# Expert layers in eight blocks of one sequence, POOL masking of the turned scores, and an inverse root by Newton steps

## The diff under test

Each expert block now holds one sequence (256 tokens), so there are eight blocks, four in each layer, and a UP step takes one PSUM bank in place of two. The `hide_t` matmuls go away; in their place POOL runs one affine select on each `prob` tile after the exponential, which writes 0 where the key lies after the query, and O waits for it. The per-head norm's inverse root, a `pow` on POOL, becomes a start value from the bits of the number (two operations on VectorE) and three Newton steps of four operations each on POOL. The gate's results have a buffer for each block. All lists of steps are new; of each list only a stretch is shown.

```diff
-FT = 2 * S
+FIRST = (Run(0, 1), Run(1, 1), Run(2, 1), Run(3, 1))
+SECOND = (Run(0, 1), Run(1, 1), Run(2, 1), Run(3, 1))
+RUNS = FIRST + SECOND
+MOST = max(run.seqs for run in RUNS)
+FT = MOST * S
...
 PLANS = {
     "PE": """
...
-9, OT 1 0, T 2 5, S 3 10, T 2 6, S 3 11, T 2 7, T 2 8, OP 1 0, NM 3 0, O 2 1, T 2 9, T 2 10, T 2 11, O 2 2, O 2 3,
+FXT 4 0, NM 2 0, NT 1 0, UP 4 0, UP 4 1, UP 4 2, UP 4 3, S 3 0, S 3 1, UP 4 4, S
+3 2, S 3 3, T 2 0, S 3 4, T 2 1, S 3 5, T 2 2, S 3 6, T 2 3, S 3 7, S 3 8, FG 4 0, S 3 9, O 2 0, T 2 4, S 3 10, T 2 5,
+S 3 11, T 2 6, V 3 0, T 2 7, T 2 8, NM 3 0, O 2 1, OT 1 0, T 2 9, T 2 10, T 2 11, DN 4 0, DN 4 1, O 2 2, O 2 3, T 3 0,
...
     "POOL": """
...
+max low 0 0, rotate 2 0, rotate 2 1, left 2 0, hide 0 0, hide 0 1, hide 0 2, hide 0 3, hide 0 4, hide 0 5, LN rstd 3
+0, hide 0 6, hide 0 7, hide 0 8, left 2 1, hide 0 9, hide 0 10, hide 0 11, low 2 0, low 2 1, max low 1 0, streams 0 0,
...
+                def hide_future(s, u):
+                    wait(pool, prob_ready, UNITS["T"] * s + u + 1)
+                    p = prob[:, u % NP]
+                    if u % 3 == 2:
+                        p, pattern = p.rearrange("k (m q) -> k m q", q=P), [[0, 8], [1, P]]
+                    else:
+                        p, pattern = p.rearrange("k (m q) -> k m q", q=S)[:, :, 0:P], [[0, 4], [1, P]]
+                    nc.gpsimd.affine_select(out=p, in_=p, compare_op=ALU.is_ge, fill=0.0, base=0, pattern=pattern,
+                                            channel_multiplier=-1).then_inc(prob_masked, 1)
...
                 def rms(s):
                     wait(pool, norm_step, NORM * (s + 1))
-                    nc.gpsimd.tensor_tensor(rrms[:], ms_eps[:], minus_halves[:], ALU.pow).then_inc(rrms_ready, 1)
+                    guess = ms_bits[:].bitcast(F32)
+                    square, left = newton[:, 0], newton[:, 1]
+                    for n in range(NEWTON):
+                        y = guess if n == 0 else rrms[:]
+                        done = 4 * (NEWTON * s + n)
+                        wait(pool, newton_step, done)
+                        nc.gpsimd.tensor_tensor(square, y, y, ALU.mult).then_inc(newton_step, 1)
+                        wait(pool, newton_step, done + 1)
+                        nc.gpsimd.tensor_tensor(left, square, ms_eps[:], ALU.mult).then_inc(newton_step, 1)
+                        wait(pool, newton_step, done + 2)
+                        nc.gpsimd.tensor_scalar(left, left, -0.5, 1.5, ALU.mult, ALU.add).then_inc(newton_step, 1)
+                        wait(pool, newton_step, done + 3)
+                        nc.gpsimd.tensor_tensor(rrms[:], left, y, ALU.mult).then_inc(newton_step, 1)
...
                     for j in range(heads):
                         for x in range(2):
-                            mm(out[:, x, j], kd[tile[x], k, h0 + j, b * P:(b + 1) * P],
-                               qs[tile[x], k, h0 + j, b * P:S], start=(j == 0), stop=False)
-                    for half in range(2):
-                        for x in range(2):
-                            last = mm(out[:, x, :, half * TILE:(half + 1) * TILE], eye[tile[x], half],
-                                      hide_t[tile[x], 0:heads], start=False, stop=(half == 1))
+                            last = mm(out[:, x, j], kd[tile[x], k, h0 + j, b * P:(b + 1) * P],
+                                      qs[tile[x], k, h0 + j, b * P:S], start=(j == 0), stop=(j == heads - 1))
                     return last
 
                 def weigh(s, g, buf):
 
-                    wait(te, prob_ready, UNITS["T"] * s + 3 * g + 3)
+                    wait(te, prob_masked, UNITS["T"] * s + 3 * g + 3)
...
+                        nc.vector.tensor_scalar(ms_bits[:], ms_eps[:].bitcast(U32), 1, None,
+                                                ALU.logical_shift_right).then_inc(norm_step, 1)
+                        wait(dve, norm_step, NORM * i + 5)
+                        nc.vector.tensor_scalar(ms_bits[:], ms_bits[:], -1.0, ROOT_GUESS, ALU.mult, ALU.add).then_inc(norm_step, 1)
```

More of the change, by code:

```diff
@@ L42 @@
 E, EH = 8, 256
-FT = 2 * S
+Run = namedtuple("Run", "first seqs")
+FIRST = (Run(0, 1), Run(1, 1), Run(2, 1), Run(3, 1))
+SECOND = (Run(0, 1), Run(1, 1), Run(2, 1), Run(3, 1))
+RUNS = FIRST + SECOND
+LAYER = len(FIRST)
+BLOCKS = len(RUNS)
+MOST = max(run.seqs for run in RUNS)
+FT = MOST * S
 FTT = FT // P
-LAYER = T // FT
-BLOCKS = 2 * LAYER
 HC = E * EH // P
@@ L66 @@
 VC = 16
-NORM = 4
+NORM = 6
+NEWTON = 3
+ROOT_GUESS = float(0x5F3759DF)
 GROUPS = 4
@@ L83 @@
[L83 to L87, removed]
@@ new lines @@
+0, UP 0 7, UP 1 0, UP 1 1, UP 1 2, UP 1 3, DN 0 4, DN 0 5, DN 0 6, DN 0 7, UP 1 4, UP 1 5, UP 1 6, FXT 2 0, DN 1 0, DN
+1 1, DN 1 2, DN 1 3, DN 1 4, UP 1 7, DN 1 5, FG 2 0, UP 2 0, XT 0 0, DN 1 6, DN 1 7, QK 0 0, QK 0 1, V 0 0, UP 2 1, UP
+2 2, FXT 3 0, XT 1 0, UP 2 3, UP 2 4, DN 2 0, DN 2 1, FG 3 0, DN 2 2, UP 2 5, QK 1 0, QK 1 1, UP 2 6, UP 2 7, S 0 0, S
+0 1, S 0 2, DN 2 3, DN 2 4, S 0 3, DN 2 5, V 1 0, S 0 4, S 0 5, DN 2 6, DN 2 7, S 0 6, UP 3 0, UP 3 1, S 0 7, S 0 8, S
+0 9, UP 3 2, UP 3 3, UP 3 4, XT 2 0, S 0 10, S 0 11, S 1 0, QK 2 0, NM 0 0, UP 3 5, QK 2 1, UP 3 6, UP 3 7, DN 3 0, DN
@@ new lines @@
+3 1, DN 3 2, DN 3 3, T 0 0, DN 3 4, T 0 1, DN 3 5, T 0 2, S 1 1, S 1 2, S 1 3, T 0 3, DN 3 6, T 0 4, DN 3 7, S 1 4, T
+0 5, T 0 6, O 0 0, S 1 5, T 0 7, O 0 1, T 0 8, T 0 9, S 1 6, T 0 10, S 1 7, T 0 11, S 1 8, S 1 9, S 1 10, S 1 11, O 0
+2, O 0 3, NM 1 0, NT 0 0, XT 3 0, V 2 0, QK 3 0, QK 3 1, T 1 0, T 1 1, S 2 0, T 1 2, S 2 1, T 1 3, S 2 2, T 1 4, S 2
+3, S 2 4, T 1 5, O 1 0, OT 0 0, T 1 6, T 1 7, S 2 5, S 2 6, O 1 1, T 1 8, S 2 7, T 1 9, OP 0 0, T 1 10, T 1 11, S 2 8,
+S 2 9, O 1 2, S 2 10, S 2 11, O 1 3, FXT 4 0, NM 2 0, NT 1 0, UP 4 0, UP 4 1, UP 4 2, UP 4 3, S 3 0, S 3 1, UP 4 4, S
@@ L96 @@
[L96 to L100, removed]
@@ new lines @@
+0, DN 0 6, F gate 1 1, DN 0 7, F gate 1 2, F shift 3 0, F gate 1 3, LN stats 0 0, F gate 1 4, F gate 1 5, FXT 2 0, F
+gate 1 6, DN 1 0, DN 1 1, LN shift 0 0, DN 1 2, FG 2 0, DN 1 3, DN 1 4, XT 0 0, DN 1 5, DN 1 6, DN 1 7, LN stats 1 0,
+QK 0 0, LN shift 1 0, QK 0 1, F gate 2 0, V 0 0, F gate 2 1, F gate 2 2, XT 1 0, FXT 3 0, F gate 2 3, F gate 2 4, F
+gate 2 5, F gate 2 6, FG 3 0, DN 2 0, DN 2 1, DN 2 2, QK 1 0, QK 1 1, S 0 0, S 0 1, DN 2 3, S 0 2, S 0 3, DN 2 4, V 1
+0, DN 2 5, S 0 4, DN 2 6, S 0 5, S 0 6, DN 2 7, LN stats 2 0, S 0 7, LN shift 2 0, S 0 8, S 0 9, XT 2 0, S 0 10, S 0
@@ new lines @@
+11, F gate 3 0, S 1 0, max left 0 0, F gate 3 1, QK 2 0, F gate 3 2, F gate 3 3, QK 2 1, F gate 3 4, F gate 3 5, F
+gate 3 6, DN 3 0, DN 3 1, DN 3 2, DN 3 3, DN 3 4, DN 3 5, S 1 1, S 1 2, S 1 3, DN 3 6, S 1 4, DN 3 7, LN stats 3 0, S
+1 5, S 1 6, S 1 7, S 1 8, S 1 9, LN shift 3 0, S 1 10, S 1 11, max left 1 0, NT 0 0, XT 3 0, V 2 0, ms 0 0, QK 3 0, QK
+3 1, S 2 0, S 2 1, S 2 2, S 2 3, S 2 4, S 2 5, S 2 6, S 2 7, OP 0 0, F stats 4 0, S 2 8, S 2 9, F shift 4 0, S 2 10, S
+2 11, FXT 4 0, max left 2 0, NT 1 0, ms 1 0, S 3 0, S 3 1, S 3 2, S 3 3, S 3 4, S 3 5, S 3 6, S 3 7, S 3 8, S 3 9, FG
@@ new lines @@
+4 0, S 3 10, S 3 11, F gate 4 0, F gate 4 1, max left 3 0, V 3 0, F gate 4 2, F gate 4 3, F gate 4 4, F gate 4 5, F
+gate 4 6, DN 4 0, DN 4 1, OP 1 0, F stats 5 0, NT 2 0, F shift 5 0, DN 4 2, DN 4 3, ms 2 0, FXT 5 0, FG 5 0, DN 4 4,
+DN 4 5, F gate 5 0, F gate 5 1, F gate 5 2, F gate 5 3, DN 4 6, OP 2 0, NT 3 0, F stats 6 0, DN 4 7, ms 3 0, F gate 5
+4, F gate 5 5, F gate 5 6, F shift 6 0, DN 5 0, DN 5 1, DN 5 2, DN 5 3, FXT 6 0, DN 5 4, DN 5 5, DN 5 6, DN 5 7, FG 6
+0, OP 3 0, F stats 7 0, F shift 7 0, F gate 6 0, F gate 6 1, F gate 6 2, F gate 6 3, F gate 6 4, F gate 6 5, F gate 6
@@ new lines @@
+exp 1 0, lambda 0 0, UP 1 3, UP 1 4, F normalise 3 0, UP 1 5, FXT 2 0, UP 1 6, normalise 0 0, UP 1 7, XT 0 0, F exp 2
+0, UP 2 0, normalise 1 0, high 0 0, UP 2 1, FXT 3 0, XT 1 0, high 0 1, mid 0 0, UP 2 2, mid 0 1, UP 2 3, UP 2 4, UP 2
+5, UP 2 6, UP 2 7, high 1 0, mid 1 0, high 1 1, mid 1 1, F exp 3 0, UP 3 0, UP 3 1, UP 3 2, normalise 2 0, XT 2 0, UP
+3 3, UP 3 4, NM 0 0, max mid 0 0, UP 3 5, UP 3 6, UP 3 7, high 2 0, T 0 0, T 0 1, T 0 2, high 2 1, T 0 3, T 0 4, T 0
+5, T 0 6, T 0 7, O 0 0, O 0 1, T 0 8, T 0 9, T 0 10, T 0 11, normalise 3 0, mid 2 0, mid 2 1, O 0 2, O 0 3, NM 1 0,
@@ new lines @@
+max mid 1 0, XT 3 0, T 1 0, T 1 1, T 1 2, T 1 3, T 1 4, T 1 5, O 1 0, OT 0 0, T 1 6, T 1 7, high 3 0, O 1 1, T 1 8, T
+1 9, T 1 10, T 1 11, high 3 1, mid 3 0, F normalise 4 0, mid 3 1, O 1 2, O 1 3, FXT 4 0, NM 2 0, max mid 2 0, UP 4 0,
+UP 4 1, UP 4 2, UP 4 3, UP 4 4, T 2 0, T 2 1, T 2 2, T 2 3, O 2 0, T 2 4, F exp 4 0, T 2 5, T 2 6, T 2 7, NM 3 0, T 2
+8, max mid 3 0, O 2 1, OT 1 0, T 2 9, T 2 10, T 2 11, O 2 2, O 2 3, T 3 0, T 3 1, T 3 2, T 3 3, T 3 4, F normalise 5
+0, T 3 5, T 3 6, O 3 0, FXT 5 0, T 3 7, T 3 8, O 3 1, T 3 9, T 3 10, F exp 5 0, T 3 11, UP 4 5, O 3 2, UP 4 6, UP 4 7,
@@ L129 @@
```

(76 more changed lines are left out.)

148 lines of the change are left out of this document (68 added, 80 removed).

## The computation

```python
x = x + 0.5 * ffn(layernorm(x))      # 32 sequences x 256 tokens x 128
x = x + attn(layernorm(x))
x = x + 0.5 * ffn(layernorm(x))      # the same weights again

def attn(x):                         # 16 heads, two score maps (s1, s2) of width 8 each
    s1 = einsum(q1, k1) * scale;  s2 = einsum(q2, k2) * scale
    s1 = where(causal, neg, s1);  s2 = where(causal, neg, s2)
    out = (softmax(s1) - lam * softmax(s2)) @ v
    out = out * rsqrt(mean(out * out) + 1e-6) * head_norm_w * (1 - LAMBDA_INIT)
    return out @ Wo.T + bo

def ffn(x):                          # 8 experts of width 256, the best 2 of each token count
    score = sigmoid(x @ gate_w.T + bias)
    comb  = top-2 of score over their sum, 0 elsewhere
    return sum over e of comb[e] * (silu(x @ w1[e].T) @ w2[e].T)
```

## Baseline

| | |
|---|---|
| time before, median of 3 | 243.61 us (243.37 to 244.6) |
| profiled execution, slowest core (core 6) | span 252.7 us, granted clock 0.866 |
| profiled execution, core 3 | span 239.1 us, granted clock 0.975 |
| TensorE matmuls busy on core 6 | 226.0 us, 2352 instructions |
| VectorE busy | 162.0 us |
| ScalarE busy | 125.8 us |
| POOL busy | 84.0 us |
| matmuls of the turned mask (`hide_t`) | x192, 17.7 us |

### Its profile

How to read it: one execution, slowest core, us unless ns; L and a number is a source line. 1 busy time by engine, 2 the same in 40 slices (tenths; PEclk the granted TensorE clock), 3 DMA queues, 4 the chain that set the end, 5 groups by cost and what they waited for, 6 DMA issues and landing times.

```text
span 252.7 us, 6047 instructions; the slowest of 8 cores (239.1 to 252.7 us)
## 1 busy us (share of the span) xinstructions
PE 226.0 (89%) x2352; PEld 188.2 (74%) x2352; DVE 162.0 (64%) x488; ACT 125.8 (50%) x176; POOL 84.0 (33%) x87
## 2 busy tenths in 40 slices
PE   0399999889986999989998967999999999999993
PEld 0388899688865997667866656766667899988993
DVE  3278866478799699974749998862224334542763
ACT  2745811647440129466778314688886413339310
POOL 2004930286122011027589539220760490000000
PEclk9999999998887788888888885788888888999998
DMA  4894001036036000003601710000000000010001
GB/s 87 179 337 36 3 24 28 3 84 171 2 81 169 1 16 3 3 13 93 162 28 47 205 32 9 0 12 10 3 0 4 0 0 3 0 41 3 1 3 41
DMA packets 13456, 12.23 MB, mean 48 GB/s; under 512 B 1782, under 2 KB 12104, under 8 KB 13384
## 3 DMA queue, kind: packets, MB, share of 16 engines
q1 hardware_dynamic: 13428, 11.84, 18.2%
HBM read 4.30 MB, written 0.75 MB: 20 GB/s over the span
## 4 chain that ended last, share of the span: by engine, by line
PE 74%; DVE 7%; POOL 7%; DMA 4%; issue 4%; ACT 2%; SPq 1%; DVEq 0%; POOLq 0%
PE psum_ps L922 63%; PE psum_ps L1015 8%; DVE nmax_sb L889 4%; DMA prob_sb<-w 3%; PE psum_ps L926 3%; POOL rrms_sb L564 2%; DVE turned_sb L869 2%; ACT prob_sb L667 2%; POOL qk_sb L595 1%; DMA qs_sb<-max_rows 1%; POOL parts_sb L602 1%; POOL qk_sb L599 1%; DMA max_rows<-nmax_t_sb 1%; PE psum_ps L1059 0%; DVE xs_sb L767 0%
## 5 line engine op out<-in xcount | busy, mean ns | idle before, releaser
L922 PE MATMUL psum_ps<-w_sb,h_sb 128*128 128x128 f32 x512 | 65.2, 292 | 0.6 <-DVE nmax_sb L889 0.6
L922 PEld LDWEIGHTS psum_ps<-w_sb,h_sb 128*128 128x128 f32 x512 | 64.5, 208 | 1.6 <-DVE nmax_sb L889 0.8
L889 DVE TENSOR_REDUCE nmax_sb<-psum_ps 128x4 f32<-128x1024 f32 (+1 forms) x48 | 56.2, 1218 | 7.1 <-PE psum_ps L922 6.8
L667 ACT ACTIVATE prob_sb<-psum_ps 128x1024 f32<-128x1024 f32 x48 | 46.9, 1023 | 17.6 <-PE psum_ps L922 17.2
L659 ACT ACTIVATE h_sb<-psum_ps 128x1024 f32<-128x1024 f32 x32 | 32.6, 1024 | 39.5 <-PE psum_ps L922 39.4
L767 DVE SCALAR_TENSOR_TENSOR xs_sb<-psum_ps,comb_sb,xs_sb 128x128 f32<-128x128 f32 x128 | 36.0, 344 | 16.4 <-PE psum_ps L922 15.9
L1015 PE MATMUL psum_ps<-prob_sb,v_sb 128*32 128x128 f32 (+1 forms) x512 | 28.4, 373 | 0.6 <-issue 0.4
L922 PE MATMUL psum_ps<-f_xt_high_sb,w_high_sb 128*128 128x512 f32 x64 | 28.4, 444 | 0.0
L922 PE MATMUL psum_ps<-f_xt_low_sb,w_high_sb 128*128 128x512 f32 x64 | 27.2, 425 | 0.0
L922 PE MATMUL psum_ps<-f_xt_high_sb,w_low_sb 128*128 128x512 f32 x64 | 27.1, 423 | 0.0
L922 PE MATMUL psum_ps<-qs_sb,kd_sb 64*128 64x256 bf16 (+1 forms) x256 | 21.4, 278 | 4.5 <-DMA qs_sb<-max_rows 3.5
(11 more groups left out here) (132 smaller groups left out, 312.9 us busy)
## 6 DMA issues: line engine op xcount, KB each, us to landing
qs_sb<-parts_sb SPq DMA_DIRECT2D x24, 128.0 KB, 2.4
kd_sb<-parts_sb SPq DMA_DIRECT2D x24, 128.0 KB, 2.4
prob_sb<-w SPq DMA_DIRECT2D x4, 256.0 KB, 7.2
w_sb<-w SPq DMA_DIRECT2D x4, 256.0 KB, 8.4
xs_sb<-x SPq DMA_DIRECT2D x2, 256.0 KB, 5.8
prob_sb<-wqk SPq DMA_DIRECT2D x1, 512.0 KB, 8.5
out<-xs_sb SPq DMA_DIRECT2D x2, 256.0 KB, 2.5
rope_sb<-rope SPq DMA_DIRECT2D x1, 256.0 KB, 7.0
```

Of the source, the lines that this page charges most:

```text
L667: nc.scalar.activation(prob[:, u % NP], got, ACT.Exp, scale=SCALE).then_inc(prob_ready, 1)
L889: nc.vector.tensor_reduce(nmax[:, b, :, h0:h0 + 512 // width], got.rearrange("p (s h k) -> p s h k", s=2, k=width), AX.X, ALU.max, negate= ...
L922: return nc.tensor.matmul(out, lhs, rhs, start=start, stop=stop)
```

## Forecast, written ahead of the run

The prediction took TensorE's list to bound the kernel. Its sum was 243.6 - 10 (mask) + 10 (UP) - 2 (start and end) - 5 (gaps) - 1 (root) = 236, rounded up to 237.5 us, range 229 to 246.

## Measured

The kernel now needs 0.6% more time.

Over 22 runs each, the changed kernel took 245.13 us (243.55 to 253.1) and the kernel before 243.35 us (242.14 to 244.97): a ratio of 1.006, with a 95% interval of 1.0043 to 1.0077. It is slower by about 1.5 us; 237.5 was predicted. In some executions, such as the changed kernel's 253.1 us, the cores of one die had a lower granted clock and took longer; the ratios in this document leave these out.

The account below looks back on a forecast made before the run.

Parts of the forecast that it names:

- 1.5 us for new waits: Whole kernel: the sum of 236 us was rounded up to 237.5 us for new waits.
- UP in short matmuls costs TensorE 10 us: UP stages: 384 matmuls of 256 columns, 54 us, replace 192 of 512, 44 us, costing about 10 us.
- TensorE's list sets the end: Whole kernel: TensorE's matmuls, busy for nine tenths of the span, were taken to set the end time.
- The mask matmuls give 10 us: Attention's T steps: removing 192 mask matmuls frees about 14 us of TensorE's time, of which 10 were counted.
- 1 us for the root: Per-head norm: twelve small POOL operations take about half the pow's 5.44 us, worth 1 us.
- The second layer's first block fills gaps, 5 us: Attention: the second layer's first block can fill TensorE's gaps there, counted as 5 us gained.
- The start gives 1 us: Kernel start: first load and norm are half as large, gaining about 1 us.
- The 1 us that was counted at the end: Kernel end: smaller blocks were said to give back 1 us there.
- POOL stays off the path: POOL: selects add about 50 us, bringing it to roughly 120 us, off the path most of the time.
- The slower kernel that was thought possible, by slow selects: Attention: selects take twice the estimate, POOL sets the pace and the time is 250 us; slower overall had 0.20.

## Afterwards

### Why the prediction was wrong

**The outcome.** The kernel became 0.6% slower (1.0043 to 1.0077), where 2.5% faster was forecast. The main cause is VectorE. With one sequence per block the gate, thirteen rounds of operations so small that halving them saves almost nothing (176 ns for 16 elements, 193 for 32), runs eight times in place of four: 37.4 us of VectorE's busy time in place of 21.4. With ten of the thirteen rounds left out in every other block (13.9 us of that) the changed kernel took 240.5 us in place of 245.1; cores with the same granted clock (0.984 to 0.988) took 236.1 us in place of 240.2. That alone is three times the measured loss. Nearly all of it comes from one gate, the fourth block's, which VectorE works on from 79.3 to 91.0 us, together with attention's row maxima and rotations. The additions behind it free TensorE's banks late, and the fourth of the 48 exponentials starts 7.8 us after the first; with most of that gate left out it starts 4.2 us after, and the last exponential comes 4.0 us earlier. In the kernel before, six exponentials ran in 5.6 us. The forecast has no term for any of this but 1.5 us for new waits: the operations that smaller blocks double on VectorE were put at nothing, without a reason. What the same cut would bring in the kernel before was not tried.

**"UP in short matmuls costs TensorE 10 us": mis-sized, it is 3 at most.** The prediction took 0.14 us for a 256-column matmul from a row of 12 matmuls in 1.69 us. That duration holds the run-out of the last matmul's own 0.28 us; the starts in the new trace are 0.117 us apart, half of the 0.233 at 512 columns. All UP matmuls together, each to the start of the next matmul, took 50 us in place of 47; the difference lies at the changes from one kind of step to another. The cost per matmul is read from the distance of starts in a long series, not from the length of a short one. This error went against the others: without the 10 us the same sum would have come to 227.5, so that the measured 245.1 lies inside the stated range is luck.

**"TensorE's list sets the end": the failed step.** A busy share of nine tenths was taken for a bound. With 128 UP matmuls left out of the changed kernel, 15 us of TensorE's spacing, the time was 247.4 us against 246.2 unaltered. A part was hidden by the granted clock, which fell from a mean of 0.977 over the cores to 0.952; between cores at 0.957 in both, 1.2 to 2.9 us came out. With 64 left out, 7.5 us, the time was 245.6 against 245.1, and 2.7 us less at an equal clock. So TensorE has a share, of these UP matmuls little over a third at most, and does not set the end by itself: its list stops where another engine's result is missing.

**"The mask matmuls give 10 us": about 4.7, root included.** The prediction counted 14 us of TensorE's time, 75 ns for each of 192 matmuls, from a row of 72 in 5.43 us. That row is not attention's scores alone: 24 of the 72 are projections of 0.12 us each. By the starts in the kernel before, four mask matmuls take 0.12 us (128 columns) or about 0.22 (256), some 7 us in all. Blocks and orders alone, with mask matmuls and pow put back, took 2.55% more than the kernel before; with the selects and Newton steps, 0.6%: 4.7 us given back. Without any selects the kernel was a further 2.0 us faster, which is what the select's own stage between exponential and output costs. Together that is 6.7 us, so here most of what left TensorE did show, unlike with UP. How much of it is the mask's and how much the root's was not tried: the forecast had 1 us for the root, and the twelve Newton steps took 3.8 us in place of the pow's 5.4, 1.6 us less for a sequence, with two more operations on VectorE.

**"The second layer's first block fills gaps, 5 us": they were not filled.** By TensorE's list, ten UP and five DN steps of the second layer now stand ahead of the last O, against two UP of double size before, and four DN steps of the first layer have moved behind the first exponential. With 0.117 us for an UP matmul and 0.112 for a DN matmul, 7.0 + 4.6 + 3.7 - 2.8 = 12.5 us of matmuls moved in, and some 7 us of mask matmuls went: 5.5 us more. From the first exponential to the last O it was 91.5 us before (91.5 to 183.0) and is 99.6 after (89.3 to 188.9), 8.1 us more; what follows the last O shrank only from 56.1 to 50.7 us. Between 76 and 172 us TensorE was idle for 13.7 us before and 15.9 after. VectorE was busy for 73.9 us of that stretch before and 81.9 after; that its work kept the gaps open is shown for the fourth block's gate and inferred for the rest.

**"The start gives 1 us": right side, 2.2.** The first exponential starts at 89.3 in place of 91.5 us. TensorE did 3.1 us less in the first expert layer from 13 to 44 us, in new waits, and 2.7 us more from 44 to 76. The 1 us that was counted at the end was not tried by itself. One of the new waits, in the timelines of ScalarE and of TensorE in the changed kernel:

```profile
28.35 1.28 ACT L725 ACT_TABLE_LOAD   x1
29.65 0.22 ACT L725 ACTIVATE ez_sb<-nz_sb 128x16 f32<-128x16 f32 x1
31.21 0.23 ACT L713 ACTIVATE lam_exp_sb<-lam_sum_sb 128x32 f32<-128x32 f32 x1 [1.35 <-DVE stream_w_sb L855]
31.46 1.28 ACT L730 ACT_TABLE_LOAD   x1
32.76 1.08 ACT L730 ACTIVATE h_sb<-psum_ps 128x512 f32<-128x512 f32 x2
```

```profile
31.27 0.28 PE L1005 MATMUL psum_ps<-f_xt_high_sb,w_low_sb 128*128 128x256 f32 x1
33.41 0.44 PE L1009 MATMUL psum_ps<-ident_sb,f_xn_sb 128*128 128x128 f32 x2 [1.86 <-ACT h_sb L730]
```

Each gate's exponential falls among Silus and makes ScalarE load a table and load the old one back, and between them ScalarE waited 1.35 us for VectorE; TensorE waits 1.86 us for the Silu. Eight gates make 16 loads (20.5 us) where there had been 8 (10.3). By the Trainium skill, "ScalarE: Activation LUTs", section "What ACT_TABLE_LOAD costs", a load takes about 1283 ns; the trace agrees, at 1283. By the same section of the Trainium skill a drain of about 1380 ns comes on top at every switch; the trace does not agree, as the activation at 29.65 us starts 0.02 us after the load before it ends. What the extra loads cost the kernel was not tried by itself; the gain from the shortened gates came with all 16 loads in place, and how the rest of the 6.2 us that blocks and orders cost (2.55%), beyond the gate, splits between the loads, the orders and the other small operations stays open.

**"POOL stays off the path": right in the main.** 0.8 and 1.5 us were estimated for the selects and 0.64 and 1.10 measured; POOL reached 110 us, where 120 was forecast, and did not become the pace. What was not foreseen is that POOL's other operations held VectorE's: seven of the gate's operations lasted 0.84 to 1.20 us, 7.0 together, each until an operation of POOL ended. The slower kernel that was thought possible, by slow selects, was not the one that came. But POOL's place in the order matters: with selects and Newton steps put into the old orders and old blocks, the kernel took 260.2 us, as TensorE waited 14.7 us before the output matmuls. The order there was made by hand, so that is a bound on nothing but itself; in these orders the new stage had no time, and TensorE paid for it.

### What to carry to other kernels

Before counting a gain from work taken off the busiest engine, ask what the second engine does in the same stage: here leaving out 128 matmuls gave nothing in time and 1 to 3 us at an equal granted clock, and leaving out forty rounds of tiny VectorE operations (ten in each of four blocks) gave 4.6 us. Where such a chain stands counts more than its sum: one gate at the start of attention carried nearly all of that. Splitting blocks doubles every operation whose cost is its fixed part, and every table switch that goes with it; count those on all engines. Before a merged row of a trace gives the price of one instruction, look at what the row holds. A mask moved behind the exponential is a new stage in a chain of in-order lists: it is cheap only if its consumer stands several steps later.

### What the runs showed of the hardware

A small VectorE operation can be held until POOL's instruction ends. In the changed kernel, VectorE's timeline and POOL's on core 4:

```profile
83.93 1.20 DVE L799 TENSOR_TENSOR pick_sb<-iota_sb,top_atf_sb 128x16 f32<-128x16 f32 x1
...
87.76 0.93 DVE L796 CAST top_atf_sb<-top_at_sb 128x2 f32<-128x2 uint32 x1
88.60 0.15 DVE L823 TENSOR_SCALAR denom_sb<-denom_sb 128x2 f32<-128x2 f32 x1
88.86 0.95 DVE L799 TENSOR_TENSOR pick_sb<-iota_sb,top_atf_sb 128x16 f32<-128x16 f32 x1
```

```profile
83.83 1.27 POOL L664 TENSOR_TENSOR qk_sb<-turned_sb 128x512 f32<-128x512 f32 x1 [1.06 <-DVE turned_sb L946]
87.39 1.26 POOL L664 TENSOR_TENSOR qk_sb<-turned_sb 128x512 f32<-128x512 f32 x1 [2.30 <-DVE turned_sb L946]
88.61 1.16 POOL L668 TENSOR_TENSOR qk_sb<-qk_sb,parts_sb 128x512 f32<-128x512 f32 x1
```

The operation that takes 176 ns elsewhere took 1.20 us and ended at 85.13, as POOL's ended at 85.10; the next ones ended at 88.69 and 89.81, beside POOL's 88.65 and 89.77. By the Trainium skill, "GPSIMD Engine Reference", section "8. Key points", POOL shares its SBUF interfaces with VectorE and gets in the way of VectorE's instructions that have two SBUF inputs or run in a two-port mode. The trace agrees for an operation with two SBUF inputs (pick), and a copy (CAST) was held too; in which mode the copy ran, the trace does not show. An operation with one input (L823, 0.15 us) ran beside POOL's unhindered. It is not the selects that did most of it: with them gone, the gate's busy time still added up to 36.1 us, against 37.4.

Fewer matmuls brought a lower granted clock. The mean over the cores was 0.978 in the changed kernel and 0.966 with 64 UP matmuls left out; on the other chip it was 0.977 and, with 128 left out, 0.952. Between 13 and 44 us of the profiled executions there, four cores of the unaltered kernel had 1.00 and four 0.94, TensorE being busy for 25.7 to 28.4 of the 31 us; with 128 matmuls left out one core had 0.94 and seven 0.89, TensorE being busy for 23.8 to 27.0. With the gates shortened and every matmul kept, the mean was 0.988. So the time alone understates what leaving matmuls out gives, and cores of equal clock have to be compared as well.
